# First attention's value products over whole key tiles, and the shared experts' gate and up products from split float32r operands

**Profile.** The page is one execution under the profiler, slowest core; times in us unless marked ns, Lnnn a source line. Parts: engine busy times, 40 slices in busy tenths (PEclk is TensorE's granted clock), DMA queues, the critical chain, the costliest instruction groups (busy, mean ns, idle before and its releaser), DMA issues. The chain is left out here.

```text
span 1358.1 us, 21365 instructions
## 1 busy us (share of the span) xinstructions
PE 1245.3 (92%) x8155; PEld 701.6 (52%) x8156; DVE 822.0 (61%) x1701; ACT 692.8 (51%) x949; POOL 118.3 (9%) x127
## 2 busy tenths in 40 slices
PE   6999999999999999999699999899999977999656
PEld 3544444444444444443355565576777755788425
DVE  4878999999999999980655542111111145322697
ACT  4337777777777777779311001122222214455495
POOL 3300000000000000000000072000000054000200
PEclk8898999999999999999799999899999997999878
DMA  6481000000000000000810021444444244000001
GB/s 204 79 218 29 13 10 11 11 11 13 13 14 13 13 14 13 2 2 2 329 53 1 0 90 35 160 156 158 163 144 167 91 71 65 1 0 1 20 0 62
DMA packets 55886, 83.35 MB, mean 61 GB/s; under 512 B 8829, under 2 KB 35453, under 8 KB 55294
## 3 DMA queue, kind: packets, MB, share of 16 engines
q1 hardware_dynamic: 51660, 73.05, 17.3%
q0 software_dynamic: 3072, 8.39, 3.1%
q10 hardware_dynamic: 1074, 0.79, 0.2%
HBM read 57.23 MB, written 24.25 MB: 60 GB/s over the span
## 5 line engine op out<-in xcount | busy, mean ns | idle before, releaser
L749 DVE TENSOR_REDUCE max_part<-ring 128x1 f32<-128x512 f32 x768 | 478.8, 684 | 39.9 <-PE ring L503 38.1
L714 ACT ACTIVATE probs<-scores 128x1024 f32<-128x1024 f32 (+1 forms) x416 | 421.2, 1026 | 103.7 <-PE scores L535 93.0
L535 PE MATMUL scores<-q_aug,k_aug 52*128 52x512 f32 (+1 forms) x832 | 290.6, 458 | 2.8 <-DVE parts L729 1.8
L503 PE MATMUL ring<-k_aug,q_aug 50*128 50x512 f32 x768 | 282.0, 456 | 3.7 <-DVE k_aug L743 1.9
L549 PE MATMUL acc<-probs,values 128*32 128x256 f32 (+1 forms) x3328 | 266.8, 393 | 2.4 <-ACT acc_sb L702 0.5
L503 PEld LDWEIGHTS ring<-k_aug,q_aug 50*128 50x128 f32 x768 | 119.6, 187 | 165.2 <-DVE max_part L749 126.5
L1552 DVE TENSOR_TENSOR ehidden<-esilu,egu 128x320 f32<-128x320 f32 x64 | 31.2, 487 | 205.6 <-ACT esilu L1515 205.6
L1456 PE MATMUL egu<-slot_rowsT,ew 128*128 128x320 f32 x512 | 143.3, 439 | 2.4 <-DMA ew<-in_ew 2.4
L549 PEld LDWEIGHTS acc<-probs,values 128*32 128x32 f32 (+1 forms) x3328 | 66.5, 108 | 132.8 <-issue 82.5
L535 PEld LDWEIGHTS scores<-q_aug,k_aug 52*128 52x128 f32 (+1 forms) x832 | 116.0, 182 | 21.5 <-ACT probs L714 13.2
L1078 PE MATMUL gu<-tokT,sw_sb 128*128 128x512 f32 x256 | 118.7, 609 | 4.4 <-DVE hidden L1170 4.3
(11 more groups left out here) (252 smaller groups left out, 1226.1 us busy)
## 6 DMA issues: line engine op xcount, KB each, us to landing
ew<-in_ew SPq DMA_DIRECT2D x48, 512.0 KB, 4.6
q_aug<-q_parts SPq DMA_DIRECT2D x90, 64.0 KB, 2.3
slots_in<-zeros SPq DMA_DIRECT2D x4, 1280.0 KB, 15.2
q_parts<-parts SPq DMA_DIRECT2D x8, 512.0 KB, 5.5
slot_rows<-slots_in SPq DMA_DIRECT2D x32, 128.0 KB, 4.1
slots_out<-y_sb SPq DMA_DIRECT2D x32, 128.0 KB, 1.8
k_aug<-k_parts SPq DMA_DIRECT2D x18, 200.1 KB, 6.9
k_parts<-parts SPq DMA_DIRECT2D x6, 512.0 KB, 5.3
```

The lines of the kernel that those rows point to most:

```text
L503: last = pe.matmul(b[:, :], q_aug[at:at + ROWS_MASKED, slot, pair, qt * P:(qt + 1) * P], k_aug[at:at + ROWS_MASKED, HG // 2 * g + pair, k ...
L535: last = pe.matmul(scores[pair][0:rows, par, :], k_aug[at:at + ROWS_ALL, HG // 2 * g + pair, t * P:t * P + rows], q_aug[at:at + ROWS_ALL, ...
L714: act.activation(probs[slot][0:rows, 2 * pair:2 * pair + 2, :], scores[pair][0:rows, :, :], ACT.Exp, scale=SCORE_SCALE).then_inc(score_fre ...
L749: dve.tensor_reduce(part[:, qt, 2 * pair + par, k:k + 1], b[:, :], AX.X, ALU.max).then_inc(ring_free, 1)
```

**Timings so far.**

| what | value |
|---|---|
| time, median of 3 | 1362.98 us (1362.74 to 1363.07) |
| profiled execution | 1361.13 us, span 1358.1 us, mean granted TensorE clock 0.959 |
| first attention | from the start to about 645 us |
| norm, transposes, gate logits of the expert stage | 647 to 665 us |
| shared experts' units and down products | 665 to 851 us |
| GpSimd's scatter of token rows | 782 to 827 us |
| busy share of the span | PE 92%, DVE 61%, ACT 51%, POOL 9% |
| gate-logit products (L1058, 16 records) | 1.9 us busy |
| copy of a 512-column transposed block by ScalarE (L1136) | 0.60 us |
| gated product on 512 columns by VectorE (L1170) | 0.69 us |

**Reference program.**

```python
# first attention: 16 heads of width 16, 2048 queries, 1601 keys
scores = jnp.einsum('bhqw,bhkw->bhqk', q, k) / np.sqrt(W)
scores = scores - 10000.0 * (1.0 - m)
p = jax.nn.softmax(scores, axis=-1)
h = jnp.einsum('bhqk,bhkw->bhqw', p, v)
x = x + h
...
# mixture of experts: 16 routed (top 2), 2 shared, hidden width 512
logits = flat @ gate_w                      # decides the routing
shared = jax.vmap(lambda w1, w3, w2: (silu(flat @ w1) * (flat @ w3)) @ w2)(sw1, sw3, sw2)
out = routed + shared.mean(0)
```

**Modification.**

1. Attention: the value products of a key tile were made in two halves of 256 queries, one behind each pair of scores. Now all 512 queries are done in four matmuls behind the first pair; behind the second pair nothing but chunks remains.
2. Shared experts: tokens and gate/up weights are split into a float32r high part and a float32r remainder. Each product becomes three float32r matmuls (high x high, high x low, low x high) instead of one float32 matmul. ScalarE writes the high parts, VectorE subtracts for the tokens' low parts and for shared expert 0, GpSimd for shared expert 1. The gate logits are still float32, from both parts, so with twice the matmuls. The raw weights are loaded into the hidden buffer, and the zeros for the slots come from a smaller tile read repeatedly.

```diff
@@ -537,20 +537,16 @@
                                      q_aug[at:at + ROWS_ALL, slot, pair, :], start=True, stop=True)
                 last.then_inc(score_ready, 1)
 
-            def weigh(it, t, half):
+            def weigh(it, t):
                 rows, g, slot = key_rows(t), group_of(it), slot_of(t)
-                cols = slice(half * BANK // 2, (half + 1) * BANK // 2)
-                if half == 0:
-
-                    pe.wait_ge(score_free, 2 * KT * it + 2 * t + 4)
-                    if t == 0:
-                        pe.wait_ge(acc_free, it + 1)
+                pe.wait_ge(score_free, 2 * KT * it + 2 * t + 4)
+                if t == 0:
+                    pe.wait_ge(acc_free, it + 1)
                 for h in range(HG):
-                    last = pe.matmul(acc[HEAD_PE * h:HEAD_PE * (h + 1), cols], values[0:rows, g, t, h, :],
-                                     probs[slot][0:rows, h, cols], start=(t == 0 and half == 0), stop=(t == KT - 1 and half == 1),
+                    last = pe.matmul(acc[HEAD_PE * h:HEAD_PE * (h + 1), :], values[0:rows, g, t, h, :],
+                                     probs[slot][0:rows, h, :], start=(t == 0), stop=(t == KT - 1),
                                      tile_position=(0, HEAD_PE * h))
-                if half == 1:
-                    last.then_inc(probs_free, 1)
+                last.then_inc(probs_free, 1)
 
             def fill(it, n):
                 entry = entries_of(it)[n]
@@ -595,10 +591,10 @@
                         elif ahead:
                             score(it + 1, 0, pair)
                         fill_until(HG * t + 2 * pair + 1)
-                        if t > 0:
-                            weigh(it, t - 1, pair)
-                        elif it > 0:
-                            weigh(it - 1, KT - 1, pair)
+                        if pair == 0 and t > 0:
+                            weigh(it, t - 1)
+                        elif pair == 0 and it > 0:
+                            weigh(it - 1, KT - 1)
                         fill_until(HG * t + 2 * pair + 2)
 
             pe.wait_ge(made, IDENT)
@@ -630,8 +626,7 @@
                 score(0, 0, pair)
             for it in range(STEPS):
                 step(it)
-            weigh(STEPS - 1, KT - 1, 0)
-            weigh(STEPS - 1, KT - 1, 1)
+            weigh(STEPS - 1, KT - 1)
             pe.wait_ge(ring_free, ENTRIES)
             turn_sums(ring[(ENTRIES - 1) % BANKS], STEPS - 1)
 
@@ -924,16 +919,18 @@
         m = Memory(nc, scope)
         ident = keep["ident"]
         norm = Norm(m, "ln2", normed)
-        tokT = m.sb("tokT", [P, DC, N])
-        sw1, sw3 = (m.sb(n, [P, SHARED, DC, F]) for n in ("sw1_sb", "sw3_sb"))
+        tok_hi, tok_lo = (m.sb(n, [P, DC, N], F32R) for n in ("tok_hi", "tok_lo"))
+        sw_lo = [m.sb(n, [P, SHARED, DC, F], F32R) for n in ("sw1_sb", "sw3_sb")]
+        sw_hi = [m.sb(n, [P, SHARED, DC, F], F32R) for n in ("sw1_hi", "sw3_hi")]
         sw2 = m.sb("sw2_sb", [P, SHARED, FC, D])
 
         gate_w, gate_b = m.sb("gate_w_sb", [P, DC, GATE_PE]), m.sb("gate_b_rows", [P, E])
         logitsT = m.sb("logitsT", [P, BANK])
         const = m.sb("const", [P, C_ALL])
-        zeros = m.sb("zeros", [P, 2560])
+        zeros = m.sb("zeros", [P, D // 2])
         silu = [m.sb(f"silu{i}", [P, BANK]) for i in range(2)]
         hidden = [m.sb(f"hidden{i}", [P, SHARED * FC, BANK]) for i in range(2)]
+        sw_raw = [[hidden[1][:, DC * (2 * s + w):DC * (2 * s + w + 1), :] for s in range(SHARED)] for w in range(2)]
         gu = [m.ps(f"gu{i}", [P, 2, BANK]) for i in range(2)]
         y_bank = [m.ps(f"y_bank{i}", [P, BANK]) for i in range(2)]
         small = m.ps("small", [P, BANK])
@@ -958,7 +955,8 @@
 
         sh_in, gate_in, const_in = m.sem("sh_in"), m.sem("gate_in"), m.sem("const_in")
         zero_set, zero_out = m.sem("zero_set"), m.sem("zero_out")
-        t_full, t_free = m.sem("t_full"), m.sem("t_free")
+        t_full, tok_rounded, t_free = m.sem("t_full"), m.sem("tok_rounded"), m.sem("t_free")
+        SW_AT = DC * NORM_GROUPS
         gate_zero, gated, gated_copied = m.sem("gate_zero"), m.sem("gated"), m.sem("gated_copied")
         logits_ready, shifted, expd = m.sem("logits_ready"), m.sem("shifted"), m.sem("expd")
         gu_ready, silu_done, h_done = m.sem("gu_ready"), m.sem("silu_done"), m.sem("h_done")
@@ -1005,21 +1003,27 @@
 
         block = scope.enter_context(nc.Block())
 
+        def split_weight(engine, s, w):
+            low, high, raw = (x.rearrange("p c f -> p (c f)") for x in (sw_lo[w][:, s], sw_hi[w][:, s], sw_raw[w][s]))
+            engine.tensor_tensor(low, raw, high.bitcast(F32), ALU.subtract).then_inc(t_free, 1)
+
         @block.sync
         def _(sp):
             sp.wait_ge(gate_zero, 1)
             sp.dma_start(gate_w[:, :, 0:E], a["gate_w"].rearrange("(c p) e -> p c e", p=P)).then_inc(gate_in, 16)
             sp.dma_start(gate_b[:, :], a["gate_b"].partition_broadcast(P)).then_inc(gate_in, 16)
             for s in range(SHARED):
-                sp.dma_start(sw1[:, s], a["sw1"][s].rearrange("(c p) f -> p c f", p=P)).then_inc(sh_in, 16)
-                sp.dma_start(sw3[:, s], a["sw3"][s].rearrange("(c p) f -> p c f", p=P)).then_inc(sh_in, 16)
+                for w, name in zip(sw_raw, ("sw1", "sw3")):
+                    sp.dma_start(w[s], a[name][s].rearrange("(c p) f -> p c f", p=P)).then_inc(sh_in, 16)
+            for s in range(SHARED):
                 sp.dma_start(sw2[:, s], a["sw2"][s].rearrange("(c p) f -> p c f", p=P)).then_inc(sh_in, 16)
             sp.dma_start(const[:, :], a["const"]).then_inc(const_in, 16)
 
             sp.wait_ge(zero_set, 1)
             for i in range(SLOTS * D // (P * 2560)):
                 r = P * 2560 // D
-                sp.dma_start(slots_in_dram[i * r:(i + 1) * r, :].rearrange("(p k) d -> p (k d)", p=P), zeros[:, :]
+                sp.dma_start(slots_in_dram[i * r:(i + 1) * r, :].rearrange("(p k) (a n) -> p (k a) n", p=P, a=2),
+                             zeros[:, :].rearrange("p (o n) -> p o n", o=1).broadcast_to([P, 2 * r // P, D // 2])
                              ).then_inc(zero_out, 16)
             layer.load(sp, a)
             sp.wait_ge(zero_out, 16 * (SLOTS * D // (P * 2560)))
@@ -1029,6 +1033,10 @@
             pool.memset(gate_w[:, :, :], 0.0).then_inc(gate_zero, 1)
             pool.wait_ge(gate_zero, 1)
             pool.memset(zeros[:, :], 0.0).then_inc(zero_set, 1)
+            pool.wait_ge(t_free, SW_AT + 2)
+            for w in range(2):
+                pool.wait_ge(tok_rounded, SW_AT + 2 + w + 1)
+                split_weight(pool, 1, w)
             pool.wait_ge(zero_out, 16 * (SLOTS * D // (P * 2560)))
             pool.wait_ge(idx_ready, TOP)
             pool.wait_ge(norm.norm_done, NT)
@@ -1054,11 +1062,13 @@
             pe.wait_ge(gate_in, 32)
 
             for c in range(DC):
-                for j in range(BLOCKS):
-                    last = pe.matmul(small[GATE_PE * j:GATE_PE * (j + 1), :], gate_w[:, c, :], tokT[:, c, j * BANK:(j + 1) * BANK],
-                                     start=(c == 0), stop=(c == DC - 1), tile_position=(0, GATE_PE * j))
+                for part in (tok_hi, tok_lo):
+                    for j in range(BLOCKS):
+                        last = pe.matmul(small[GATE_PE * j:GATE_PE * (j + 1), :], gate_w[:, c, :],
+                                         part[:, c, j * BANK:(j + 1) * BANK].bitcast(F32),
+                                         start=(c == 0 and part is tok_hi), stop=(c == DC - 1 and part is tok_lo),
+                                         tile_position=(0, GATE_PE * j))
             last.then_inc(gated, 1)
-            pe.wait_ge(sh_in, 16 * 3 * SHARED)
             pe.wait_ge(const_in, 16)
 
             def search_round(n):
@@ -1073,10 +1083,14 @@
                 s, f = divmod(u, FC)
                 if n >= 2:
                     pe.wait_ge(h_done, n - 1)
-                for j, w in enumerate((sw1, sw3)):
-                    for c in range(DC):
+                for j in range(2):
+                    if blk == 0 and f == 0:
+                        pe.wait_ge(tok_rounded, SW_AT + 2 * s + j + 1)
+                        pe.wait_ge(t_free, SW_AT + 2 * s + j + 1)
+                    products = [(w[j], tok, c) for c in range(DC) for w, tok in ((sw_hi, tok_hi), (sw_hi, tok_lo), (sw_lo, tok_hi))]
+                    for i, (w, tok, c) in enumerate(products):
                         last = pe.matmul(gu[n % 2][:, j, :], w[:, s, c, f * P:(f + 1) * P],
-                                         tokT[:, c, blk * BANK:(blk + 1) * BANK], start=(c == 0), stop=(c == DC - 1))
+                                         tok[:, c, blk * BANK:(blk + 1) * BANK], start=(i == 0), stop=(i == len(products) - 1))
                     if j == 1:
                         last.then_inc(gu_ready, 1)
                     search_round(first_round + j)
@@ -1133,10 +1147,19 @@
```

(30 more changed lines are left out.)

**Predicted.** TensorE was taken to bound mid-attention by a little, with VectorE binding after the change. From 1363 us, 20 for the attention and 15 for gate and up were subtracted, giving 1328 us, range 1312 to 1347.

**Outcome.** New time over old: 1.0185, so slower.

The changed kernel took 1387.7 us (median; 1382.2 to 1396.3), the kernel before 1362.9: ratio 1.0185, 95% interval 1.0147 to 1.0223. It is slower by 25 us, where 35 us less were forecast. The profiled execution took 1396.3 us; it is the longest of the four.

What follows compares the result with a forecast made beforehand.

Steps and rivals of the forecast that it cites:

- TensorE is the limit by a little, VectorE close behind: Mid-attention before the change: TensorE busy 79.6 of 80 us, VectorE 74.7, ScalarE 61.6, with VectorE waiting for ring chunks.
- One switch of the array less per tile, worth 0.14 us in the value products and 0.2 us in the score groups, so TensorE's 2.47 us fall to about 2.1: Attention, each key tile: one switch pair out of two remains, so TensorE's time falls from 2.47 to about 2.1 us.
- the first term: Attention's value products: about 0.14 us of switching cost saved per key tile.
- the second: Attention's score groups: about 0.2 us of switching cost saved per key tile.
- VectorE then binds, 20 us gained: Attention: VectorE's 5.3 us slack in 80 caps the gain at 32 us; 20 counted, as three banks bridge 1 us.
- a starved ring: Attention: the ring starves behind the long value block and attention gains nothing; part of the 1377 us case, slower 0.04.
- the other side: Whole kernel slower, about 1377 us: float32r matmuls at 0.33 us, 5 us preparation, no attention gain; slower 0.04.
- Gate and up from three float32r products gain 15 us: Shared experts' gate and up: some 28 us less in units, of which part is returned, leaving 15 us.
- The units: Gate and up products: 384 float32r matmuls at 0.22 us need about 85 us, some 28 us less than before.
- The rival in which a new weight costs 0.33 us a matmul: Gate and up: 384 float32r matmuls with new weights take 127 us; part of the 1377 us case, slower 0.04.
- Ahead of the first unit: Experts' stage before the units: 5 us lost to doubled gate logits and the tokens' low parts on VectorE's path.
- The first block: Experts' first block: about 3 us of the gain returned because routing binds VectorE there.

**Why the prediction was wrong.**

**Main cause.** TensorE computes chunks of scores into a ring of three PSUM banks, and VectorE reduces each to its maxima. The whole-tile value products put four such chunks of TensorE's in-order program between two value blocks, where there had been two. The fourth chunk waits until VectorE has reduced the first, and the next value block waits behind the fourth. This closes a loop over both engines: value block 1.00 us, first chunk 0.53, reduction and hand-over 0.75, fourth chunk 0.42, together 2.70 us a key tile, where it had been 2.47 with TensorE busy throughout. A step of the attention grew from 34.6 to 36.5 us, 25 us in 13 steps and 1 us behind them; with the four falls of the clock below that is the 38.2 us by which the attention ended later in the trace. With only the attention part of the change the kernel took 1406.9 us beside 1363.3. With VectorE's reduction then cut to half of the columns and nothing else changed, the step fell from 36.5 to 33.15 us (1339.7 us in one run); the same cut in the kernel before gave only 0.35 us a step. With the halves of 256 queries put together behind the first pair of scores the step was 36.55 us, so it is the place and not the width of the products.

**"TensorE is the limit by a little, VectorE close behind": right.** TensorE was busy 79.6 of 80 us, VectorE 74.7, and a much shorter reduction took only 0.35 us off a step of 34.6 us.

**"One switch of the array less per tile, worth 0.14 us in the value products and 0.2 us in the score groups, so TensorE's 2.47 us fall to about 2.1": the first term is there, the second no run shows.** The block takes 1.00 us instead of twice 0.57, so 0.14 us less. The rest of a tile took 1.70 us in the changed kernel, where it had been twice 0.67, since TensorE then stood before a full ring. Even with the halved reduction a tile took 2.43 us, 1.44 of it behind the value block. The loop gives 2.44 us there too, so what TensorE by itself would need is not shown, and 2.1 us was never reached.

**"VectorE then binds, 20 us gained": the step that failed.** It asked only whether VectorE runs dry during a value block of 1 us, that is, whether three banks hold enough work for it. The other direction was left out: whether TensorE can place all chunks that its program has ahead of the next block. Each engine has slack by its own sum (VectorE 68.5 of 80 us busy afterwards), and the time is in the loop. The forecast named a starved ring as the other side, but gave it no loss in the attention at all ("gains nothing"); the measured loss from the loop was 26 us.

**The clock: not in the forecast.** In the changed kernel the granted clock fell to 0.57 to 0.71 in four stretches of 8 us of the attention, about 3 us lost each, so some 12 us in the profiled execution. From 112 us to the end of the attention none of the five traces with steps of 34.6 us or less has a fall there, and each of the three with steps of 36.5 us has four. What TensorE did before: it was no longer busy throughout (77.8 instead of 79.6 of 80 us). That these gaps bring the falls is argued and not shown. No run isolates it, and a smaller busy share alone did not do it later in the same attention, where TensorE was busy 17.94 of 20 us at the full granted clock:

```profile
640.00:660.00 20.00, 17.94 (x122) 6.14 (x114) 6.64 (x15) 16.15 (x19) 0.00 (x0) 1.00 0.01 2
```

The Trainium skill, "TensorE: Matmul & The Clock Gate", section "A second HAM failure mode: psum-queue depth-cycling", tells of a kernel whose clock went back and forth because TensorE idled briefly and often between groups of matmuls while cycling through PSUM banks. The traces here agree in kind: short waits at the ring in every tile, and four falls.

The changed kernel's times spread from 1382 to 1396 us, with mean clocks of 0.949 to 0.935. The two fastest, 1382.2 and 1383.2 us, are near what the loop and the experts' part give without any fall (an estimate: 1362.9 us, 26 more and 5.5 less, makes 1383.4). The falls can't be said to be the whole of the spread, for the kernel before also ran from 1359.8 to 1386.8 us in a later measurement, with mean clocks of 0.959 to 0.934.

**"Gate and up from three float32r products gain 15 us": right direction, about half the size.** With this part alone the kernel took 1356.2 us beside 1363.3 (ratio 0.9937, interval 0.989 to 0.9985), and the stage shrank by 5.5 us in the changed kernel and 8 us alone. Term by term:

- The units (one unit is the gate and up products of 128 hidden columns for 512 tokens): 28 us were forecast, 22.6 came. An ordinary unit fell from 3.43 to 2.72 us. Starts of the new products lie 0.227 us apart, against 0.22 assumed, so 384 of them need 87 us and not 85. The larger error was on the side of before. The forecast's own price of 0.86 to 0.93 us a float32 matmul gives 110 to 119 us for the 128, so 25 to 34 us saved; it took 28 without a reason. The upper price comes from the 118.7 us of busy time, in which each run of matmuls carries an overhang at its end; by the distance between starts (0.429 us for each of 256 records, 3.43 us for the eight of a unit) they took 110 us. Timeline of the new products:

```profile
710.21 0.39 PE L1092 MATMUL gu<-tok_lo,sw_hi 128*128 128x512 f32 x1
...
710.44 0.40 PE L1092 MATMUL gu<-tok_hi,sw_sb 128*128 128x512 f32 x1
...
710.67 0.39 PE L1092 MATMUL gu<-tok_hi,sw_hi 128*128 128x512 f32 x1
```

  The rival in which a new weight costs 0.33 us a matmul falls with the 0.227. The Trainium skill, "TensorE: Matmul & The Clock Gate", section "Wait — 56ns, not 53.3ns?", gives 215.7 ns from start to start for back-to-back matmuls of 512 columns at the full clock; the trace is 11 ns above it, with a new weight for every matmul.
- Ahead of the first unit: 5 us were forecast to be lost, 7 us were. The gate products took 6.4 us (703.43 to 709.87) instead of 1.9: twice the matmuls, and nearly all at a granted clock of 0.50, where before it had risen to 1.00 by the time they began. The other 2.3 us passed ahead of them; TensorE stood 1.4 us for the low parts of the last tokens.
- The first block: 3 us of the gain were to be lost to routing; 5.0 of 5.7 us went, the stretch from the first unit to the turned keys being 26.6 instead of 27.3 us. TensorE stood 3.9 us before the third unit. Up to 1.9 us of this come from GpSimd: its two subtractions of 2.4 us each held up a VectorE subtraction, 2.37 us instead of 0.42. With those subtractions on VectorE it was back at 0.42 us. The Trainium skill, "SBUF — State Buffer", section "Who interferes with whom", says that a VectorE instruction with two SBUF inputs contends with a GpSimd instruction that reads SBUF, and that the one issued later is blocked whole; the trace agrees, the instruction having ended 0.3 us after GpSimd's.
- Search rounds and the ternary weights: 5 us were to be returned, and 5.1 were, but not where the forecast had them. From the keys to the end 11.9 us were saved, where 24 units at 0.71 us make 17.0. A unit with two search rounds fell from 3.88 to 3.22 us, so the rounds took back 0.05 us each time and not 3 us in sum. About 3 us were lost beside the ternary weights' work on VectorE, where two units together took 13.1 us instead of 11.5 (with the experts' part alone 11.6), and 2 us in the second and third unit of the second block. The scatter stayed off the path, as forecast.

**What to carry to other kernels.**

When a block on an in-order engine is merged or moved, count for each ring how many productions now stand between two passes of that block. If they are more than the banks, the consumer's latency can join the block in one loop, and the loop's sum, not any engine's busy share, then sets the pace; here four chunks over three banks did. Halving a consumer's instruction in both kernels told in two runs whether it was in the loop (3.4 us a step) or beside it (0.35 us). No run moved a chunk back ahead of the value block or added a bank, so what the wide block would gain without the loop stays open.

**What was unexpected of the hardware.**

The granted clock fell to its lower level in the middle of an attention in which TensorE was still busy 97% of the time (77.8 of 80 us): four times behind 112 us in the profiled execution of the changed kernel, and never there in that of the kernel before at 99.5% (79.6 of 80). Ahead of 112 us both had one fall.
